# State-space scan stage of a two-layer model: from single states to pairs of states, with the gate and output product regrouped

## The diff under test

Work goes by pairs of states. One scan covers 128 x 1024 elements; the decay's first element of the second state is a zero cleared once, which separates the two recurrences. delta*u is copied by PE into PSUM bank 0 once for each block (copy_du), and the B rows of a batch are copied by ACT to SBUF once (BR, 16 rows), as the C rows are; DVE multiplies the two with one instruction for a pair. POOL multiplies whole pairs by C, and makes the B product of the last pair of each block only. Softplus works in place in PSUM. The gate projection and its silu are made for each block in the middle of it, the result is written over u, and the output product is made in groups of channel groups whose sums are added to the residual one group after the other; 8 of its 64 tile products are left behind the last scan instead of 32. The core of the diff:

```diff
+PER = NS // 2
+NQ = NK * PER
+BQ_ = DC * PER
+POOL_P = (7,)
+BY_POOL = [q for q in range(NQ) if q % PER in POOL_P]
+RANK = [sum(p % PER not in POOL_P for p in range(q)) for q in range(NQ + 1)]
+AHEAD = {q - (2 if q % BQ_ == PER - 1 else 4): q for q in BY_POOL}
+LAG = 2
+FRONT = 9
...
+ROW_AT = {}
+for i, row in enumerate(ROWS):
+    if row[1] == 0 and i >= FRONT:
+        ROW_AT.setdefault(int((i - FRONT) * 0.7), []).append(i)
+    elif row[1] == 1:
+        j, f = divmod(i - 2 * NS, 4)
+        ROW_AT.setdefault(2 * (BQ_ - PER) + 3 + int(3.1 * j + 0.8 * f), []).append(i)
+WO_GROUPS = [(0, (0, 1, 2, 3)), (0, (4, 5, 6, 7)), (1, (0, 1, 2, 3)), (1, (4, 5))]
+WO_REST = (6, 7)
+WO_TILES = [(g, t) for g in range(len(WO_GROUPS)) for t in range(TS_)]
+WO_FROM, WO_STEP = (70, 148, 200, 238), (10, 10, 8, 4)
+WO_AT = {}
+for g, t in WO_TILES:
+    for i, c in enumerate(WO_GROUPS[g][1]):
+        WO_AT.setdefault(WO_FROM[g] + WO_STEP[g] * t + 2 * i, []).append((g, t, c))
+ADD_AT = {}
+for g, t in WO_TILES:
+    ADD_AT.setdefault((WO_FROM[g] + WO_STEP[g] * t + 2 * len(WO_GROUPS[g][1]) + 1) // 2, []).append(TS_ * g + t)
+NADD = len(WO_TILES) + TS_
...
+        BR = at(R0 + 8192, NS * S).rearrange("p (n t) -> p n t", n=NS)
...
-        HS = at(o, 4 * S).rearrange("p (k t) -> p k t", k=4); o += 4 * S
...
+        DB = at(o, 4 * S).rearrange("p (k n t) -> p k n t", k=2, n=2); o += 4 * S
...
+        G = [at(o, 2 * S), at(o + 2 * S, 2 * S), at(39460, 2 * S)]; o += 4 * S
...
+        HN = 3
+        HS = at(46504, HN * 2 * S).rearrange("p (k n t) -> p k n t", k=HN, n=2)
+        HF_ = at(46504, HN * 2 * S).rearrange("p (k t) -> p k t", k=HN)
...
-                V.tensor_tensor(D[:, k % 2, :], D[:, k % 2, :], SPL, ALU.add).then_inc(d_done, 1)
...
+                V.tensor_tensor(D[k % 2], D[k % 2], bank(DT), ALU.add).then_inc(d_done, 1)
...
+            def times_b(q):
+                if q % PER in POOL_P:
                     return
-                dve.wait_ge(b_ps, RANK[m] + 1)
...
-                V.tensor_tensor(DB[:, m % 3, :], DU[:, m // NS % 2, :], bank(RANK[m] % 2), ALU.mult)\
+                k, p, r = q // PER, q % PER, RANK[q]
+                if k % DC == 0:
...
+                if p == 0:
+                    dve.wait_ge(dup_done, k + 1)
+                if r >= 2:
+                    dve.wait_ge(scan_done, RANK.index(r - 1))
+                V.tensor_tensor(DB[:, r % 2], bank(0).unsqueeze(1).broadcast_to([P, 2, S]), BR[:, 2 * p:2 * p + 2, :], ALU.mult)\
                  .then_inc(dbu_done, 1)
-            def scan(m):
-                if m in BY_POOL:
...
+            def scan(q):
+                if q % PER in POOL_P:
+                    dve.wait_ge(dbp_done, BY_POOL.index(q) + 1)
+                    db = DBP
                 else:
-                    dve.wait_ge(dbu_done, RANK[m] + 1)
-                dve.wait_ge(da_done, m + 1)
-                if m >= 4:
-                    dve.wait_ge(g_done, m - 3)
-                db = DBP if m in BY_POOL else DB[:, m % 3, :]
-                V.tensor_tensor_scan(HS[:, m % 4, :], bank(2 + m % 3), db, 0.0, ALU.mult, ALU.add)\
-                 .then_inc(scan_done, 1)
+                    dve.wait_ge(dbu_done, RANK[q] + 1)
+                    db = DB[:, RANK[q] % 2]
+                dve.wait_ge(da_done, 2 * q + 2)
+                if q >= HN:
+                    dve.wait_ge(g_done, q - HN + 1)
+                V.tensor_tensor_scan(HF_[:, q % HN, :], bank(2 + 2 * (q % 2), 2), db.rearrange("p n t -> p (n t)"), 0.0,
+                                     ALU.mult, ALU.add).then_inc(scan_done, 1)
...
-                dve.wait_ge(wo_ps, i + 1)
+                dve.wait_ge(ysum, PER * (k + 1))
+                u = U[:, b, c, :]
+                V.scalar_tensor_tensor(u, u, CP[:, c, 6:7], bank(YS), ALU.mult, ALU.add).then_inc(y_read, 1)
+            def add_scan(a, i, ps):
+                dve.wait_ge(wo_ps, a + 1)
+                if a >= TS_:
+                    dve.wait_ge(x_scan, a - TS_ + 1)
                 V.tensor_tensor(X[:, i, :], X[:, i, :], ps, ALU.add).then_inc(x_scan, 1)
...
             times_b(0)
-            for m in range(UNITS):
-                k, n = m // NS, m % NS
-                if m + 1 < UNITS:
...
+            for q in range(NQ):
+                k, p = q // PER, q % PER
+                if q + 1 < NQ:
+                    times_b(q + 1)
+                scan(q)
+                for a in ADD_AT.get(q, ()):
+                    g, t = divmod(a, TS_)
+                    add_scan(a, TS_ * WO_GROUPS[g][0] + t, bank(MISC))
+                if k >= 1 and p == 1:
                     gate(k - 1)
-                if k + 1 < NK and n == 13:
+                if k + 1 < NK and p == 3:
...
+            statistics(3, 0)
             gate(NK - 1)
-            statistics(3, 0)
-            for i in range(TS_, NT):
-                add_scan(i, bank(i % 2))
-                normalise(3, (i - TS_,))
+            normalise(3, range(TS_))
+            for t in range(TS_):
+                add_scan(len(WO_TILES) + t, TS_ + t, bank(2 + t))
...
+                G_.tensor_tensor(DU[:, k % 2, :], D[k % 2], U[:, b, c, :], ALU.mult).then_inc(du_done, 1)
...
+            def pool_times_b(q):
...
+                else:
+                    pool.wait_ge(u_ps, NK)
+                G_.tensor_tensor(DBP, DU[:, k % 2, :].unsqueeze(1).broadcast_to([P, 2, S]), BR[:, 2 * p:2 * p + 2, :], ALU.mult)\
+                  .then_inc(dbp_done, 1)
+            def times_c(q):
...
+                k, p = q // PER, q % PER
...
+                pool.wait_ge(scan_done, q + 1)
...
+                    pool.wait_ge(ysum, q - GN + 1)
+                G_.tensor_tensor(G[q % GN], HF_[:, q % HN, :], CR[:, 2 * p:2 * p + 2, :].rearrange("p n t -> p (n t)"), ALU.mult)\
+                  .then_inc(g_done, 1)
...
             def times_gate(k):
...
                 pool.wait_ge(y_read, k + 1)
...
+                pool.wait_ge(gs_done, k + 1)
+                G_.tensor_tensor(U[:, b, c, :], U[:, b, c, :], GT, ALU.mult).then_inc(y_done, 1)
...
+            for q in range(NQ):
+                k, p = q // PER, q % PER
+                times_c(q)
+                if p == 2 and k:
+                    times_gate(k - 1)
+                if p == 5 and k + 1 < NK:
+                    times_u(k + 1)
+                if q in AHEAD:
+                    pool_times_b(AHEAD[q])
...
+                kind, b, n = ROWS[i]
...
+                act.wait_ge(row_ps, i + 1)
+                if b and kind == "C":
+                    act.wait_ge(g_done, q + 1)
+                elif b and q in BY_POOL:
+                    act.wait_ge(dbp_done, BY_POOL.index(q) + 1)
+                elif b:
+                    act.wait_ge(dbu_done, RANK[q] + 1)
+                A.activation((BR if kind == "B" else CR)[:, n, :], bank((2, 3, 6)[i % 3] if i < FRONT else MISC), ACT.Copy)\
+                 .then_inc(row_ev, 1)
...
+            def silu_gate(k):
+                act.wait_ge(g_ps, k + 1)
...
+                A.activation(GT, bank(DT), ACT.Silu).then_inc(gs_done, 1)
+                A.preload_act_table_set("natural_log_exp_and_others")
...
+                    A.activation(D[k % 2], bank(DT), ACT.Relu, bias=bias).then_inc(mx_done, 1)
+                    act.wait_ge(mx_done, k + 1)
+                    A.activation(bank(DT), bank(DT), ACT.Abs, bias=bias).then_inc(abs_done, 1)
...
+                    own.step(A.activation(bank(DT), bank(DT), ACT.Exp, scale=-1.0))
...
+                    A.activation(bank(DT), bank(DT), ACT.Ln, bias=const("one")).then_inc(sp_done, 1)
...
+            def decay(q, h):
...
+                at_ = (2 + 2 * (q % 2) + h) * BANK
+                if n == 0:
+                    act.wait_ge(d_done, k + 1)
+                if q >= 2 and h == 0:
+                    act.wait_ge(scan_done, q - 1)
+                A.activation(psum[:, at_ + h:at_ + S], D[k % 2][:, h:S], ACT.Exp,
+                             scale=AC[:, NS * (k % DC) + n:NS * (k % DC) + n + 1]).then_inc(da_done, 1)
...
+            for q in range(NQ):
+                k, p = q // PER, q % PER
+                for h in range(2):
+                    for i in ROW_AT.get(2 * q + h - 3, ()):
+                        row(i)
+                    decay(q, h)
...
+                if k + 1 < NK and p == 1:
+                    softplus(k + 1, 0)
+                if k + 1 < NK and p == 2:
+                    softplus(k + 1, 1)
+                    softplus(k + 1, 2)
+                if p == 6:
+                    silu_gate(k)
...
+            def row(i):
...
+                elif i == 2 * NS:
+                    pe.wait_ge(x_scan, TS_)
+                elif i > FRONT:
+                    pe.wait_ge(row_ev, i)
+                T.matmul(bank((2, 3, 6)[i % 3] if i < FRONT else MISC), PICK[:, n, :], CS if kind == "C" else BS,
+                         start=True, stop=True).then_inc(row_ps, 1)
...
+            def copy_du(k):
...
```

(226 more changed lines are left out.)

244 lines of the change are left out of this document (67 added, 177 removed).

## What the kernel has to compute

```python
proj = hidden_states @ W_in.T
u, gate = jnp.split(proj, 2, axis=-1)
x = causal depthwise convolution of u, 4 taps
u = jax.nn.silu(x + conv_b)
dt, Bm, Cm = jnp.split(u @ Wx.T, [R, R + N], axis=-1)      # each then RMS-normalised
delta = jax.nn.softplus(dt @ Wdt.T + dt_bias)
def step(state, xs):                                       # 1024 channels x 16 states
    d_t, B_t, C_t, u_t = xs
    dA = jnp.exp(d_t[..., None] * A)
    state = dA * state + (d_t * u_t)[..., None] * B_t[:, None, :]
    y_t = jnp.einsum('bdn,bn->bd', state, C_t)
    return (state, y_t)
y = (ys + u * D_param) * jax.nn.silu(gate)
return y @ W_out.T
```

## Where the time went without the edit

| | us |
|---|---|
| median of 3 runs | 1421.97 |
| lowest to highest | 1421.07 to 1422.39 |
| the profiled execution's own time | 1414.59 |
| span of the profiled execution | 1412.8 |
| busy PE / DVE / ACT / POOL over the span | 1202.0 / 1165.7 / 814.6 / 592.2 |
| first start of a scan (L824) | 781.0 |
| last start of a scan (L824) | 1254.8 |

### Its profile

The page is one execution under the profiler, slowest core; times in us unless marked ns, Lnnn a source line. Parts: engine busy times, 40 slices in busy tenths (PEclk is TensorE's granted clock), DMA queues, the critical chain, the costliest instruction groups (busy, mean ns, idle before and its releaser), DMA issues. The chain is left out here.

```text
span 1412.8 us, 13389 instructions
## 1 busy us (share of the span) xinstructions
PE 1202.0 (85%) x3932; PEld 505.4 (36%) x3932; DVE 1165.7 (83%) x1554; ACT 814.6 (58%) x1011; POOL 592.2 (42%) x598
## 2 busy tenths in 40 slices
PE   6778888888668898988798888999888888988998
PEld 4423333332333333433343233343233223325643
DVE  7878888885999999997677999999999999963311
ACT  1148888888798888984114866777744444411100
POOL 0276667653000000000000777888888888850000
PEclk9959999999888999999999999999989999998899
DMA  6000000000000000110100000000100000020000
GB/s 260 1 1 2 2 2 1 1 2 1 15 31 15 30 12 0 53 23 1 60 0 0 0 0 1 0 1 1 60 1 0 1 1 0 1 101 0 8 23 30
DMA packets 17271, 26.22 MB, mean 19 GB/s; under 512 B 7504, under 2 KB 7760, under 8 KB 16944
## 3 DMA queue, kind: packets, MB, share of 16 engines
q1 hardware_dynamic: 17200, 25.37, 5.3%
HBM read 23.13 MB, written 2.10 MB: 18 GB/s over the span
## 5 line engine op out<-in xcount | busy, mean ns | idle before, releaser
L1060 POOL TENSOR_TENSOR arena<-arena 128x512 f32<-128x512 f32 x256 | 325.5, 1282 | 70.5 <-DVE arena L824 66.3
L1617 PE MATMUL psum<-arena 128*128 128x512 f32 x512 | 281.1, 633 | 42.0 <-POOL arena L1060 40.0
L824 DVE TENSOR_TENSOR_SCAN arena<-psum,arena 128x512 f32<-128x512 f32 x256 | 308.6, 1210 | 4.0 <-ACT psum L1299 2.9
L1299 ACT ACTIVATE psum<-arena 128x512 f32<-128x512 f32 x256 | 175.5, 690 | 187.8 <-DVE arena L824 160.7
L1138 ACT ACTIVATE arena<-arena 128x1024 f32<-128x1024 f32 (+2 forms) x210 | 223.9, 1106 | 50.4 <-DVE arena L649 37.7
L649 DVE SCALAR_TENSOR_TENSOR arena<-arena 128x1024 f32<-128x1024 f32 (+2 forms) x182 | 207.0, 1188 | 0.0
L580 DVE TENSOR_REDUCE arena<-psum 128x1 f32<-128x512 f32 x256 | 169.6, 685 | 41.2 <-PE psum L1385 38.8
L1499 PE MATMUL psum<-arena 128*128 128x512 f32 (+1 forms) x352 | 166.5, 634 | 15.9 <-ACT arena L1173 15.9
L949 POOL TENSOR_TENSOR arena<-arena 128x4 f32<-128x4 f32 x8 | 8.9, 1115 | 395.0 <-DVE arena L473 395.0
L812 DVE TENSOR_TENSOR arena<-arena,psum 128x512 f32<-128x512 f32 x224 | 148.4, 663 | 11.7 <-PE psum L1610 10.4
L1089 ACT ACTIVATE arena<-psum 128x1024 f32<-128x1024 f32 x128 | 126.1, 1022 | 38.6 <-PE psum L1403 38.5
(11 more groups left out here) (164 smaller groups left out, 1627.2 us busy)
## 6 DMA issues: line engine op xcount, KB each, us to landing
arena<-w SPq DMA_DIRECT2D x20, 256.0 KB, 3.0
arena<-w_in SPq DMA_DIRECT2D x2, 2048.0 KB, 8.2
arena<-w SPq DMA_DIRECT2D x1, 2752.0 KB, 18.5
arena<-x SPq DMA_DIRECT2D x2, 1024.0 KB, 9.0
arena<-arena SPq DMA_DIRECT2D x128, 1.0 KB, 1.7
arena<-w_out SPq DMA_DIRECT2D x1, 2048.0 KB, 8.8
arena<-lora_b SPq DMA_DIRECT2D x1, 2048.0 KB, 8.5
out<-arena SPq DMA_DIRECT2D x8, 256.0 KB, 2.0
```

Source lines behind the costliest of these rows:

```text
L824: V.tensor_tensor_scan(HS[:, m % 4, :], bank(2 + m % 3), db, 0.0, ALU.mult, ALU.add)\
L1060: G_.tensor_tensor(G[:, m % GN, :], HS[:, m % 4, :], CR[:, n, :], ALU.mult).then_inc(g_done, 1)
L1299: A.activation(bank(2 + m % 3), D[:, k % 2, :], ACT.Exp, scale=AC[:, NS * (k % DC) + n:NS * (k % DC) + n + 1])\
L1617: T.matmul(bank(6 + k % 2), ident, G[:, m % GN, :], start=(n == 0), stop=(n == NS - 1)).then_inc(ysum, 1)
```

## Expected

DVE was taken to bound the scan stage. 26 us gained there, 34 lost to idle time and 22 gained in the tail made 14 us less, 1408 us, range 1388 to 1434.

## On the chip

New time over old: 1.0303, so slower.

| | before | changed |
|---|---|---|
| median, us | 1422.18 | 1465.08 |
| lowest to highest, us | 1421.07 to 1424.09 | 1464.78 to 1467.12 |
| ratio to before, 95% interval | | 1.0303 [1.0285, 1.0321] |
| profiled execution, time / span, us | 1414.59 / 1412.8 | 1467.12 / 1465.3 |
| first scan starts, us | 781.0 | 790.6 |

The change makes the kernel about 43 us slower; 1408 was forecast, in a range of 1388 to 1434. Measured from the first convolution (702.9 us in the trace before, 708.6 in the one after; the code ahead of it is the same), the two profiled executions differ by 46.8 us: 3.9 more up to the first scan, 59.6 more from the first to the last scan start, 16.7 less behind it. That is 4 more than the medians differ by (42.9): the profiled execution of the kernel before ran some 7 us under its median.

The account below looks back on a forecast made before the run.

Parts of the forecast that it names:

- DVE's work: DVE, scan stage: a block falls from 28.4 to 26.8 us, 26 us off over 16 blocks.
- The prices per instruction: DVE, scan stage: 1.11 us for a double B product and 2.22 for a double scan.
- almost no fixed cost: DVE, scan stage: instruction starts show almost no fixed cost for each, so pairing gives little.
- The delta add: DVE, scan stage: the add of delta, now reading PSUM, takes 0.6 us instead of 1.52.
- The seam: Between blocks, DVE waits for POOL's delta*u and PE's copy: about 3 us at each of 15, 45 us.
- The idle time in all: Scan stage: waits between blocks and for row copies, less idle time already there, lose about 34 us.
- The credit: Scan stage: 21 us of idle time already there hides nearly half of the 45 us of waits between blocks.
- strongest counter-case: Scan stage: PE runs late in every block by 2 us more, 32 us, giving 1440 us; slower had 0.25.
- The row copies: Bursts of row copies on ACT, in the first block and between the batches, cost perhaps 8 us more.
- The tail: PE, behind the last scan: 24 tile products of 0.91 us leave the end, 22 us less.

## Looking back

### Why the prediction was wrong

The forecast was 14 us faster, from 26 us less DVE work, 34 us more idle time and a tail shorter by 22; measured were 43 us slower. The main cause of the measured outcome is idle time of DVE (VectorE, which sets the pace of the scan stage) in that stage: about 98 us where the kernel before had 17. The forecast allowed 53 in all, so this term of the sum is the step that failed. The largest part of it is the seam between blocks: 53 us of waiting for delta*u of the next block, which POOL makes only behind the sixth C product and PE then copies. With that product and copy made earlier and nothing else changed, the waits shown for it fell from 50.1 to 11.3 us and the kernel took 1433.5 instead of 1465.1 us (ratio to the kernel before 1.0091 instead of 1.0303). The second cause is an output bank that goes round through DVE: with the adds of batch 1's tiles one scan earlier alone it took 1444.1 us, and with both edits 1416.2, a ratio of 0.9971 to the kernel before.

- DVE's work: forecast 26 us less, measured about 21 less (457 to 436). The prices per instruction were right: 1.12 to 1.14 and 2.20 us for the double ones against 1.11 and 2.22. That there is almost no fixed cost was read from rows of one size, which cannot show it; the double rows do. Left out were the residual adds: 15 stand between the first and the last scan now for 4 before, 11 x 0.58 = 6 us.
- The delta add: forecast 0.6 us with one input in PSUM instead of 1.52 with both in SBUF; it took 0.66 as shown, 0.58 to the next start. Right.
- The seam: forecast 3 us at each of 15, 45 us; measured 53. The size was nearly right by luck, since the way to it was wrong. The chain was counted from the third scan, with five double products of POOL in a row (four C products and its own B product). The trace shows POOL idle ahead of the sixth product, so that the chain is only that product (2.35), delta*u (1.27) and the copy (1.1) from the sixth scan's end, 4.9 us against the 2.2 of the seventh scan, so 2 to 3 us in an ordinary seam. Some 14 of the 53 us are not this chain: in the first seam POOL waited for ACT's row copies, and in three others PE came to the copy about 4 us late. The two ways differ in what they advise: moving POOL's B product behind delta*u left the time at 1463.1 us. Counted without the C products' waits for their scans, a queue seems fuller than it is.
- The idle time in all. The forecast set 45 us of seams and 8 of row copies against 21 us of old idle time that would vanish in them; that gives 32, where its text says about 34. The credit was not the fault: the old waits are gone, among them 9.9 us in 15 waits for B rows that PE made for each unit and no longer makes. The fault is the total of 53 us for the changed kernel, against about 98 measured, net +81. Of the 45 us that it lacked, 8 are in the seams, 20 at the gate steps and the last scan in batch 1 (next point), 4 in B products that wait for the scan just ahead of them, since there are two buffers for them now instead of three, and the rest in shorter waits that were not tried one by one.
- What the sum had no term for: the wait of PE for DVE's add at each tile of batch 1. It shows as 16 us of DVE's waits at the gate steps of batch 1, 4.4 at the last scan and about 5 more in two seams; the run with the adds one scan earlier took 19 us off, and in it PE's own waits for the adds fell from 18.0 to 3.5 us. The forecast's strongest counter-case, PE late in every block by 2 us, 32 us in all, was near it, but not the same: PE was late at three of the fifteen seams, once because it was full (the fifth seam, 3.8 us), once while it stood for ACT's row copies and once while it stood for DVE's add. Even that case gave 1440 us, 25 less than measured. That matmuls run strictly in program order is stated by the Trainium skill, page "TensorE: Matmul & The Clock Gate", section "The mechanism". The trace agrees: with the bank held until the add, everything behind it in the queue moved by 2.72 us and more.
- The row copies: 8 us forecast. About 8.5 us of waits lie in the first block outside its seam (2.0 for a decay, 5.7 for rows, 0.7 for POOL). By the trace the copies also have a part in the first seam, the eighth seam and a scan wait of 1.5 us just ahead of the eighth, some 8 us more, and the front before the first scan is 3.9 us longer. So they cost about twice the forecast. This is only read from the trace, not tried.
- The tail: forecast 22 us less, measured 16.7. The 24 tile products left it, 64 records in 30 us before and 16 in 7.6 after. What was not counted: from the last scan's start to the first of those products it is now 12.3 us instead of 6.0 (1324.0 to 1336.3, before 1254.8 to 1260.8), since the last C product and its sums are double ones and four tiles are normalised ahead of the products instead of between them.

In short, the step that failed is the idle time of the changed stage, put at 53 us and measured as about 98. Its largest missing term is the PSUM bank that PE fills and DVE empties, about 20 us outside the seams, which the sum put at nothing. What stays open is how to win back the 13.7 us by which the stage is still longer than before with both edits. The trace of that kernel shows there 8.7 us for the copy, 8.1 for decays, 7.8 in waits that no row names, 5.7 for rows and about 4 in the waits for the scan just ahead.

### What to carry to other kernels

Where two loops pass a buffer through several engines, write down for each hand-over the instruction that starts it and what its last engine does meanwhile; the product or copy that the next block needs belongs ahead of the current block's own work, as soon as its inputs are there. A drain of a one-buffer PSUM bank that is queued behind a long instruction stalls the engine that fills it and all that is behind in that engine's queue; issue the drain one long instruction earlier. Making instructions twice as wide here saved under 0.1 us for each of 128 pairs, while the idle time of the stage grew by 81 us, so count the waits first.

### What the runs showed of the hardware

- In the kernel before, the add of two SBUF inputs, 128 x 512 float32, took 0.66 to 1.65 us on DVE, median 1.59. In four of the 16 it took 0.66 to 0.69, and POOL was idle through each of them; in the ten of 1.59 us and more POOL worked during two thirds of it, and the other two lie between, by how long POOL worked. With one input in PSUM the same add took 0.66 us with POOL busy. From start to start this was worth 0.9 us for a block.
- A double scan costs 2.20 us from start to start, two single ones 2.26; a double B product 1.12 to 1.14 against 1.16. Instructions on DVE in a full row have nearly no fixed cost, though each shows some 0.08 us more than the distance to the next. A double C product on POOL is 2.36 us against two of 1.28.
- A scan costs twice what a product of the same size does, 2.20 against 1.12 us. The Trainium skill, page "DVE: opcode table, instruction layouts, handler registers and perf-mode slots", section "6. Datapath and trigger behaviour", says of the built-in scan that it "runs at half throughput"; these rows agree.
- The granted clock of the same code differs from run to run. Windows from the last transposes on (us; busy PE, PEld, DVE, ACT, POOL; clock; DMA), the kernel before and the changed kernel:

```profile
1297.00:1327.00 30.00, 28.95 (x108) 21.90 (x109) 14.62 (x46) 5.62 (x14) 0.00 (x0) 0.62 0.00 1
...
1349.00:1379.00 30.00, 28.31 (x106) 21.72 (x107) 15.08 (x47) 5.27 (x14) 0.00 (x0) 0.62 0.00 1
```

and the one with both edits:

```profile
1304.00:1334.00 30.00, 26.61 (x129) 17.86 (x130) 14.85 (x47) 6.53 (x15) 0.00 (x0) 0.95 0.01 1
```

In the first two, part of the stretch ran at the lower of the two levels, 1.2 instead of 2.4 GHz; from the last transposes to the end the three take 115.9, 116.0 and 110.7 us. The wait of PE just ahead of the transposes does not tell them apart: it was 4.6 us in the changed kernel and in the one with both edits. Of the seven profiled executions of this case five took 115.9 or 116.0 us for this stretch and two 110.7 and 110.9. Differences of 5 us between single executions of this kernel can come from this alone.
